# A two-expert routed layer: expert outputs added into the residual in memory, token ids scattered instead of rows

## What was changed

The route stores each normed chunk once, in order (`xn`), and scatters pairs of numbers in place of rows: the token, and where its weight lies. All lists are filled with pairs that point to spare rows beforehand, so the zero rows behind each list's end, and the clearing of `outs` in the first stage, fall away. The route's loop is written out. In the experts stage each tile's pairs are loaded, GpSimd gathers its rows of `xn` by token, later the pairs again and the shares; ScalarE scales the output by the share as it copies it, and an indirect DMA of GpSimd adds the rows to `x12` in memory. The weights are loaded from ScalarE's queue, after the first tile of an expert. The last stage loads `x12`, norms and stores.

```diff
-        self.x12 = scratch("x12", [T, E])
-        self.rows = scratch("rows", [NX * CAP, E])
-        self.outs = scratch("outs", [TILES * P, E])
-        self.slots = ctx.enter_context(nc.sbuf_tensor("slots", [P, 2 * NT], F32))
+        self.x12 = scratch("x12", [T + P, E])
+        self.xn = scratch("xn", [T + P, E])
+        self.ids = scratch("ids", [NX * CAP, 2], U32)
+        self.shares = scratch("shares", [2 * T + 1, 1])
...
-                def clear(n):
-                    rows_of = g.outs[bass.ds(n * CLEARED * P, CLEARED * P), :]
-                    sp.dma_start(rows_of.rearrange("(t p) n -> p t n", p=P),
-                                 zeros[:].unsqueeze(1).to_broadcast([P, CLEARED, E])).then_inc(outs_cleared, 16)
...
                 front(0, o)
-            for o in range(AHEAD):
-                step(0, o)
-            with eng.Fori(0, NT // BUFS - 2) as n:
-                for o in range(AHEAD, AHEAD + BUFS):
-                    step(n, o)
-            for o in range(AHEAD + NT - 2 * BUFS, NT):
+            for o in range(NT):
                 step(0, o)
...
-        def end_lists(eng, lists):
-            eng.wait_ge(ends_ready, 1)
-            eng.wait_ge(set_up, SET_UP)
-            for x in lists:
-                end = eng.value_load(list_end[0:1, x:x + 1], min_val=x * CAP, max_val=x * CAP + T)
-                eng.dma_start(g.rows[bass.ds(end, P), :], zeros[:]).then_inc(padded, 16)
...
+                    sp.wait_ge(xn_ready, c + 1)
+                    sp.dma_start(g.xn[bass.ds(c * P, P), :], xn[b][:]).then_inc(xn_stored[b], 16)
...
                 run(sp, lambda n, o: None, step)
-                end_lists(sp, range(NX // 2))
-                sp.wait_ge(padded, 16 * NX)
+                sp.wait_ge(weights_ready, 2)
+                sp.dma_start(g.shares[0:2 * T, :].rearrange("(p n) o -> p (n o)", p=P),
+                             g.weights[:].rearrange("p a n -> p (a n)")).then_inc(shares_stored, 16)
...
+                for n, name in enumerate(("L0_ffn_WgT", "L0_ffn_WuT", "L0_ffn_WdT")):
+                    act.dma_start(*expert_matrix(g, name, n, 0)).then_inc(g.raw_loaded[n], 16)
...
+                act.dma_start(g.x12[T:T + P, :], zeros[:]).then_inc(ends_filled, 16)
+                act.dma_start(g.xn[T:T + P, :], zeros[:]).then_inc(ends_filled, 16)
+                act.dma_start(g.shares[2 * T:2 * T + 1, :], zeros[0:1, 0:1]).then_inc(ends_filled, 16)
...
                     dve.wait_ge(slot_f_ready, 2 * (c + 1))
+                    reuse(dve, sent[b], n, o, 32)
                     nc.vector.tensor_copy(slot[b][:], slot_f[:]).then_inc(slot_ready, 1)
-                    columns = g.slots[:, bass.ds(2 * c, 2)] if not isinstance(c, int) else g.slots[:, 2 * c:2 * c + 2]
-                    nc.vector.tensor_copy(columns, slot_f[:]).then_inc(kept, 1)
...
-                        nc.gpsimd.indirect_dma_start(out=g.rows[:, :], out_offset=bass.IndirectOffsetOnAxis(ap=slot[b][:, i:i + 1], axis=0),
-                                                     in_=xn[b][:], in_offset=None).then_inc(sent[b], 16)
+                        nc.gpsimd.indirect_dma_start(out=g.ids[:, :], out_offset=bass.IndirectOffsetOnAxis(ap=slot[b][:, i:i + 1], axis=0),
+                                                     in_=ids[:, c, i, :], in_offset=None).then_inc(sent[b], 16)
...
-                pool.wait_ge(set_up, SET_UP)
-                for n, name in enumerate(("L0_ffn_WgT", "L0_ffn_WuT", "L0_ffn_WdT")):
-                    pool.dma_start(*expert_matrix(g, name, n, 0)).then_inc(g.raw_loaded[n], 16)
+                pool.dma_start(g.ids.rearrange("(a b) o -> a (b o)", a=P), g.ins["c_pads"].rearrange("(a b) o -> a (b o)", a=P)).then_inc(pads_filled, 16)
+                pool.wait_ge(consts, 16 * CONSTS)
+                hold(pool, pads_filled, 16, pool_gate)
...
-                    rows = g.rows[bass.ds(e * CAP + i * P, P), :]
-                    sp.wait_ge(xT_done, t)
-                    sp.dma_start(x[:], rows).then_inc(x_loaded, 16)
+                    sp.wait_ge(x_loaded, 16 * (t - 1))
+                    sp.dma_start(next_ids[:], g.ids[bass.ds(e * CAP + i * P, P), :]).then_inc(next_ids_loaded, 16)
...
+                    else:
+                        load(e, tiles - 1, b + e + tiles + 2)
...
-                names = ("L0_ffn_WgT", "L0_ffn_WuT", "L0_ffn_WdT")
-                with pool.Fori(1, NX) as e:
-                    for n, name in enumerate(names):
-                        hold(pool, lo_ready, (e - 1) * SPLITS + (n + 1) * PIECES, pool_gate)
-                        pool.dma_start(*expert_matrix(g, name, n, e)).then_inc(raw_loaded[n], 16)
+                def rows(k):
+                    hold(pool, next_ids_loaded, 16 * k, pool_gate)
+                    hold(pool, xT_done, k, pool_gate)
+                    nc.gpsimd.indirect_dma_start(out=x[:], out_offset=None, in_=g.xn[:, :],
+                                                 in_offset=bass.IndirectOffsetOnAxis(ap=next_ids[:, 0:1], axis=0)).then_inc(x_loaded, 16)
+                def shares(t):
+                    hold(pool, done_ids_loaded, 16 * (t + 1), pool_gate)
+                    nc.gpsimd.indirect_dma_start(out=share[:], out_offset=None, in_=g.shares[:, :],
+                                                 in_offset=bass.IndirectOffsetOnAxis(ap=done_ids[:, 1:2], axis=0)).then_inc(share_loaded, 16)
+                def add(t):
+                    hold(pool, y_ready, t + 2, pool_gate)
+                    nc.gpsimd.indirect_dma_start(out=g.x12[:, :], out_offset=bass.IndirectOffsetOnAxis(ap=done_ids[:, 0:1], axis=0),
+                                                 in_=y[:], in_offset=None, compute_op=ALU.add).then_inc(y_added, 16)
+                def first(e, b, more):
+                    rows(b + e + 3)
+                def tile(e, i, t):
+                    shares(t - 1)
+                    rows(t + e + 3)
+                    add(t - 1)
+                def last(e, i, t, more):
+                    shares(t - 1)
+                    if more:
+                        rows(t + e + 3)
+                    add(t - 1)
+                    if not more:
+                        hold(pool, y_added, 16 * (t + 1), pool_gate)
+                pool.dma_start(share[:], g.shares[0:P, :]).then_inc(y_added, 16)
+                rows(1)
+                rows(2)
+                run(pool, first, tile, last)
...
+                def ids(e, i, t):
+                    act.wait_ge(y_added, 16 * (t + 1))
+                    with nc.allow_non_contiguous_dma(reason="two numbers a row"):
+                        act.dma_start(done_ids[:], g.ids[bass.ds(e * CAP + i * P, P), :]).then_inc(done_ids_loaded, 16)
                 def out(t):
 
-                    at = nc.s_assert_within(t, 0, TILES - 1, skip_runtime_bounds_check_because="all lists have at most TILES tiles")
-                    act.wait_ge(y_stored, 16 * (t + 1))
+                    act.wait_ge(share_loaded, 16 * (t + 1))
+                    act.wait_ge(y_added, 16 * (t + 1))
                     act.wait_ge(down_done, t + 2)
-                    nc.scalar.copy(y[:], psY[:]).then_inc(y_ready, 1)
-                    act.wait_ge(y_ready, t + 2)
-                    act.dma_start(g.outs[bass.ds(at * P, P), :], y[:]).then_inc(y_stored, 16)
-                def first(e, b):
+                    nc.scalar.activation(y[:], psY[:], ACT.Copy, scale=share[:, 0:1]).then_inc(y_ready, 1)
+                def first(e, b, more):
                     silu(b)
                     split_x(b + e + 2)
                     split_inner(b)
-                def tile(e, t):
+                    if more:
+                        for n, name in enumerate(("L0_ffn_WgT", "L0_ffn_WuT", "L0_ffn_WdT")):
+                            hold(act, lo_ready, e * SPLITS + (n + 1) * PIECES, act_gate)
+                            act.dma_start(*expert_matrix(g, name, n, e + 1)).then_inc(raw_loaded[n], 16)
+                def tile(e, i, t):
                     silu(t)
+                    ids(e, i - 1, t - 1)
                     split_x(t + e + 2)
                     out(t - 1)
                     split_inner(t)
...
                         split(e + 1, 0)
+                    ids(e, i - 1, t - 1)
+                    if more:
                         split(e + 1, 1)
                     out(t - 1)
                     if more:
                         split(e + 1, 2)
-                    else:
-                        hold(act, y_stored, 16 * (t + 1), act_gate)
...
-                def place_outs():
-                    nc.vector.tensor_scalar(skip[:], g.tiles[:, 0, :], float(P), -float(CAP), ALU.mult, ALU.add).then_inc(skip_ready, 1)
-                    dve.wait_ge(skip_ready, 1)
-                    for x in range(1, NX):
-                        nc.vector.tensor_scalar(behind[:, x - 1, :], g.slots[:], float(x * CAP), skip[:, x - 1:x], ALU.is_ge,
```

(134 more changed lines are left out.)

74 lines of the change are left out of this document (14 added, 60 removed).

## What the kernel has to compute

```python
x = layernorm(x + linear_attention(x))          # x: 2048 tokens x 512, f32
r = x + causal_softmax_attention(rmsnorm(x)) @ Wo.T
xn = rmsnorm(r) * w_ln2
top_logits, top_idx = top_k(xn @ Wr.T, 2)       # 8 experts
w = softmax(top_logits)                         # two weights a token
moe[t] = sum over its two experts e of  w[t,e] * (silu(xn @ Wg[e].T) * (xn @ Wu[e].T)) @ Wd[e].T
out = layernorm(x + (r + moe))                  # the outer residual and the inner one
```

## Where the time went without the edit

| what | us |
|---|---|
| median of 3 runs | 1953.09 (1952.02 to 1957.26) |
| the profiled execution, its own time | 1956.13 |
| its span in the profile | 1954.4 |
| TensorE busy in the span | 1748.9 (89%) |
| VectorE busy | 1011.8 (52%) |
| ScalarE busy | 753.6 (39%) |
| GpSimd busy | 625.7 (32%) |

### Its profile

The page is one execution under the profiler, slowest core; times in us unless marked ns, Lnnn a source line. Parts: engine busy times, 40 slices in busy tenths (PEclk is TensorE's granted clock), DMA queues, the critical chain, the costliest instruction groups (busy, mean ns, idle before and its releaser), DMA issues. The chain is left out here.

```text
span 1954.4 us, 30523 instructions
## 1 busy us (share of the span) xinstructions
PE 1748.9 (89%) x10240; PEld 1254.8 (64%) x10241; DVE 1011.8 (52%) x2245; ACT 753.6 (39%) x1378; POOL 625.7 (32%) x590
## 2 busy tenths in 40 slices
PE   6999997997899999999999585999999999999960
PEld 5888876995444444444443364778787787878750
DVE  5656655234776776776760376433424324141428
ACT  3222224331346555655656333333424324141410
POOL 2511122231256666666667355000000000000015
PEclk9999998997789999999999787999999999999995
DMA  6222224674022132122000675414134134040028
GB/s 217 77 76 102 76 76 143 206 234 131 17 76 63 28 87 61 29 87 61 20 12 6 215 244 187 153 35 160 61 128 161 49 145 161 27 166 27 33 82 283
DMA packets 120144, 205.26 MB, mean 105 GB/s; under 512 B 17368, under 2 KB 50904, under 8 KB 119928
## 3 DMA queue, kind: packets, MB, share of 16 engines
q1 hardware_dynamic: 90608, 120.13, 19.4%
q0 software_dynamic: 22656, 71.99, 10.3%
q10 hardware_dynamic: 6792, 12.06, 1.7%
HBM read 135.82 MB, written 68.16 MB: 104 GB/s over the span
## 5 line engine op out<-in xcount | busy, mean ns | idle before, releaser
L1342 POOL TENSOR_TENSOR sa_pair_sum<-sa_probs 128x512 f32<-128x512 f32 (+1 forms) x320 | 367.7, 1171 | 206.8 <-ACT sa_probs L1314 205.4
L1314 ACT ACTIVATE sa_probs<-sa_psS 128x512 f32<-128x512 f32 (+1 forms) x640 | 323.3, 562 | 270.8 <-PE sa_psS L1262 136.5
L1245 PE MATMUL sa_psM<-stack_k,stack_q 96*128 96x512 f32 (+3 forms) x640 | 277.0, 448 | 18.9 <-DVE sa_piece_max L1376 7.8
L1376 DVE TENSOR_REDUCE sa_piece_max<-sa_psM 128x1 f32<-128x512 f32 x384 | 249.0, 681 | 83.3 <-PE sa_psM L1245 82.7
L1262 PE MATMUL sa_psS<-stack_q,stack_k 97*128 97x512 f32 (+1 forms) x640 | 250.4, 400 | 8.9 <-DMA stack_q<-sa_shift 6.6
L1245 PEld LDWEIGHTS sa_psM<-stack_k,stack_q 96*128 96x128 f32 x640 | 128.7, 204 | 129.8 <-DVE sa_piece_max L1376 52.6
L2099 DVE TENSOR_TENSOR ex_inner<-ex_gate,ex_psU 128x512 f32<-128x512 f32 x72 | 49.3, 686 | 249.5 <-PE ex_psU L186 249.5
L1944 POOL DMA_DIRECT2D raw_g<-L_ffn_WgT_in x7 | 5.3, 762 | 456.8 <-DVE ex_lo_g L2089 456.8
L1283 PE MATMUL sa_psO<-sa_probs,sa_v 128*32 128x512 f32 (+1 forms) x1280 | 148.4, 583 | 3.1 <-ACT sa_values L1321 2.6
L1372 DVE CUSTOM_DVE_ANT_0 sa_masked<-sa_psM,mask 128x128 bf16<-128x128 f32 (+3 forms) x256 | 121.1, 480 | 53.2 <-PE sa_psM L1245 50.1
L1262 PEld LDWEIGHTS sa_psS<-stack_q,stack_k 97*128 97x128 f32 x640 | 124.0, 195 | 38.2 <-ACT sa_probs L1314 14.8
(11 more groups left out here) (257 smaller groups left out, 3455.5 us busy)
## 6 DMA issues: line engine op xcount, KB each, us to landing
raw_g<-L_ffn_WgT_in POOLq DMA_DIRECT2D x8, 2048.0 KB
raw_u<-L_ffn_WuT_in POOLq DMA_DIRECT2D x8, 2048.0 KB
raw_d<-L_ffn_WdT_in POOLq DMA_DIRECT2D x8, 2048.0 KB
ex_x<-rows_dram SPq DMA_DIRECT2D x44, 256.0 KB, 2.6
outs_dram<-la_zeros SPq DMA_DIRECT2D x8, 1280.0 KB, 5.5
outs_dram<-ex_y ACTq DMA_DIRECT2D x36, 256.0 KB, 2.0
stack_k<-k_hi_dram SPq DMA_DIRECT2D x48, 128.0 KB
stack_q<-q_hi_dram SPq DMA_DIRECT2D x96, 64.0 KB
```

Of the source, the lines that this page charges most:

```text
L1245: ins = nc.tensor.matmul(bank[:, 0:width], q_st[own][j][0:R, tile * P:(tile + 1) * P], k_st[own][j][0:R, p * QB:p * QB + width], start=Tru ...
L1314: nc.scalar.activation(probs[i % 2][j][:, r, first:QB], psS[u % NB][:, first:QB], ACT.Exp, scale=SCALE).then_inc(probs_ready, 1)
L1342: nc.gpsimd.tensor_tensor(pair_sum[i % 2][j][:, first:QB], probs[i % 2][j][:, 0, first:QB], probs[i % 2][j][:, 1, first:QB], ALU.add).then ...
L1376: nc.vector.reduce_max(piece_max[:, j, t, p:p + 1], psM[at % TAKES % NB][:, 0:width], AX_X).then_inc(max_taken, 1)
```

## Forecast, written ahead of the run

It took TensorE to bound the experts stage, VectorE the combine stage, and chains between engines the route. Terms of -24 - 10 + 3 + 3 + 3 = -25 us gave 1928 us, range 1914 to 1946.

## Measured

Change in run time: -0.75%.

| | before | after |
|---|---|---|
| median, us | 1957.2 (5 runs, 1952.02 to 1963.16) | 1941.46 (5 runs, 1940.32 to 1947.34) |
| ratio | | 0.9925, 95% interval 0.9907 to 0.9943 |
| span of the profiled execution | 1954.4 | 1945.4 |

The kernel is 15.7 us faster by the medians (14.7 us by the ratio, whose interval is 11 to 18 us). Its 1941.46 us lie inside the forecast range (1914 to 1946) but 13.5 us above the 1928 us forecast: the gain forecast was 25 us, from a kernel before of 1953.1 us.

A forecast was written before the change was run, and what follows sets the result against it.

The forecast's parts named there:

- The last stage: Combine stage: two weighted additions, 12.0 us each, leave VectorE and the gathers go; 34 us in place of 58, gain 24 us.
- The route: Stage ahead of the experts: zero rows, loop and copy save 10 us, moving expert 0's weights costs about 3 us.
- 5 us for the zero rows that fall away: Route's end: issuing zero rows behind the lists (4.87 us) and their landing before the experts' first load go, saving 5 us.
- 5 us for the written-out loop and the saved copy: Route: writing out the loop and making one copy fewer a chunk give perhaps 5 us.
- 3 us for moving expert 0's weights to the start of the route: Route's start: loading expert 0's weights there costs the route's first loads about 3 us.
- The start of the experts stage: First tile needs ids and then a gather, some 3 us more, paid back by placing work removed from VectorE.
- The pairs behind 6 MB of weights in one queue: Middle of experts stage: second ids load waits 18 us in ScalarE's queue, one output per expert some 8 us late; 3 us in all.
- The tail of the experts stage: End of experts stage: the last addition in memory lands about 3 us later than a store did.
- The strongest way to a slower kernel: Experts stage: late outputs, slower additions and ScalarE's waiting cost TensorE 1.5 us on 36 tiles, 54 us, giving 1982 us; slower: 0.08.

## Afterwards

### Why the direction was right and the gain fell short

The main cause of the gain is the last stage, which fell from 60.2 to 32.9 us, and it needed both halves of the change there: the row gathers and the weighted additions both left it. With the row gathers alone left out of the old stage it took 56.3 us and the kernel 5.6 us less (1951.99 against 1957.62 us); with the two weighted additions alone left out it took 60.7 us and the kernel the same (1958.72 us); with both left out it took 44.4 us and the kernel 17.6 us less (1940.81 against 1958.44 us). So two limits lay at nearly the same length: VectorE's arithmetic, busy 47 of 60 us, and whatever came with the gathers, which is 16.8 MB of traffic at 280 GB/s (DMA engines 0.81 busy), GpSimd issuing 32 gathers for 45.0 us almost without a pause, and two output buffers whose stores landed late. Of the second limit only the buffers were tried alone: with the additions left out and the gathers kept, 16 loads ahead and four output buffers brought the stage from 60.7 to 53.7 us. Traffic and GpSimd's issuing were not told apart. The last 11.5 us, from 44.4 to 32.9, came with the rest of the stage's new form: 16 loads ahead, four output buffers, statistics ahead of the reciprocal, and no copies of slots and weights (4.7 us of VectorE's work). No run took these one by one.

Point by point:

- **The last stage, forecast at 34 us in place of 58, a gain of 24.** Measured 32.9 in place of 60.2, a gain of 27.3 us. The forecast named both limits of the new stage, some 24 us of arithmetic that remain (VectorE is busy 21.3 us) and the memory's 25 us for 8.4 MB at 340 GB/s, and put the stores behind the loads. The trace has that wait: 8.2 us pass with issuing the 16 loads, and 6.56 us more until the first store has landed. The forecast did not price the two apart, so that the total came so close is in part luck. It also called the stage before bound by VectorE and took the 24 us of additions as the gain. VectorE did wait for rows only at the start there (6.3 us), but with the additions out and the gathers kept the stage stayed at 60.7 us: a second limit stood right behind the first, and the forecast's sum came true only because the gathers left together with the additions.
- **The route, forecast 7 us shorter, measured 3.4 us longer.** The sum was 5 us for the zero rows that fall away, 5 us for the written-out loop and the saved copy, less 3 us for moving expert 0's weights to the start of the route. This is the step that failed, and its worst term is the last. With the weights issued as late as before the change, and the zeros ahead of them, the route took 115.4 us in place of 125.1, so the move cost 9.7 us and not 3. The other terms, 10 us together, came to 6.3 us (121.7 to 115.4 us), net of one store a chunk and a sixth constant that the change adds and the sum left out. Half of the zero rows' 5 us did not come: from VectorE's count of the tiles to the experts' first load it was 10.3 us before and is 7.9 us in that kernel, as the shares' store is issued there and 5.2 us pass from it to that load. The two shares of the 10.4 us missed are thus 6.7 and 3.7 us. Why the move is so dear is in the rows: for the first 20 us the DMA engines were 0.95 busy at 349 GB/s, mostly with weights that nobody needed for another 120 us, and the first chunk, on whose loads everything waits, was converted 18.8 us after the stage's first load in place of 7.4; later chunks won some of that back. The Trainium skill, page "DMA: Bandwidth & Descriptors", section "Queues, rings and completion order", has each DMA engine take turns between the queues that have work, packet by packet; the trace agrees so far as the first chunk, 11.4 us late, neither came through untouched nor waited for all 6.3 MB, which are 18 us at 349 GB/s. The forecast had the contention with the first loads in mind and put too low a price on it.
- **The start of the experts stage, 3 us for pairs and then a gather, paid back by the placing work on VectorE.** The forecast had them cancel. Measured 2.4 us that stay: the second tile's output was copied 57.9 us after the stage's first load before and is scaled 60.3 us after it now.
- **The pairs behind 6 MB of weights in one queue, an output 8 us late once an expert, TensorE untouched but for 3 us.** The late output is there: the first tile's is scaled 47.9 us after the stage's first load, 7.8 us later than before, and the next is late only by the start's 2.4 us. The profile has no wait of TensorE for it. From the second tile's output to the last tile's second gate activation 593.5 us pass, where it was 597.4 us, so the middle gained 3.9 us. The same section of the Trainium skill's page "DMA: Bandwidth & Descriptors" says that each DMA engine takes one ring's descriptors in order; the trace agrees, as the 1 KB of pairs issued at 1259.24 us, behind the weights issued from 1252.92 us on, let GpSimd go on only at 1273.15 us, where such a load has a median of 1.7 us. The gain in the middle fits ScalarE's shorter way from the output to the next high parts (0.59 in place of 1.21 us, with no store issued between) and TensorE's shorter waits for VectorE's low parts of the inner tile (5.8 in place of 10.8 us). No run took this alone, so this cause of the gain is read from the trace and not shown.
- **The tail of the experts stage, 3 us for the addition in memory.** Measured 8.2 us: 3.2 us because the last tile's pairs wait for the addition of the tile before to land, and 5.0 us because the last addition is issued by GpSimd and lands later than a store did (medians of 4.9 and 2.0 us). With tiles of its own for the last pairs and shares, the two last scalings came 7.7 us apart in place of 11.6. The forecast saw the second part, and too small, and not the chain in the first.

The experts stage as a whole is 6.7 us longer. The sum had +6 for it (3 in the middle and 3 at the tail), so its total came out nearly right, and that was luck: the middle was 6.9 us too dear, the tail 5.2 us and the start 2.4 us too cheap. Between the 25 us forecast and the 17.2 us that the stages show lie 7.8 us: the route's 10.4 and the experts' 0.7, less the last stage's extra 3.3 us.

The strongest way to a slower kernel, late outputs and additions that cost TensorE 1.5 us on each of 36 tiles, did not come: the profile shows no wait of TensorE for a share or an addition.

### What to carry to other kernels

- Where one engine and the transfers both fill a stage, taking work off one alone may give nothing: look at every column of the window, the issuing engine's too, and price a change by the longest of what is left. The additions' 24 us were worth nothing with the gathers in place and 11.9 us of the stage without them (56.3 to 44.4 us).
- Before a stage's length is put down to traffic, look at what its engines wait for. At 0.88 busy DMA engines and 311 GB/s VectorE stood behind no transfer for 26 of 53.7 us, in the old stage without its additions and with more buffers.
- A large load that is needed late belongs behind the small loads that a stage's first work waits for, also when it goes through another queue, and small transfers of the same issuing engine belong ahead of it. The two together were worth 9.7 us here.
- Read-modify-write chains in memory hide well in a long matmul loop and show at its end; give the last link its own buffers (3.9 us at the stage's end here).

### What the hardware showed that was not expected

- An issue can take long behind a large load: behind 6.3 MB of weights in its queue a 256 KB store's issue on ScalarE took 11.24 us, where the same store ahead of the weights took 0.37 us, and the engine stood idle for 15.7 us before its next conversion, in place of 6.4 us. On SyncE single issues took 4.14 and 4.67 us in the changed kernel while ScalarE's weights were moving; but in the kernel whose store took 11.24 us three of SyncE's issues took 0.33 to 0.54 us beside the same weights, so a large load in another queue does not always slow them, and what decides it is open.
- By the medians of the experts stage an addition of 128 rows in memory landed in 4.9 us, a gather of as many rows in 3.3 us, and a plain store in 2.0 us. GpSimd was busy 1.6 us with issuing an addition, 1.1 us with a gather of rows and 1.0 us with one of shares, and in the old last stage it started a gather every 1.26 us at best.
